# A decoder layer on one core: a few instructions reordered on four engines, and one load issued later

**Profiler page.** How to read it: one execution, slowest core, us unless ns; L and a number is a source line. 1 busy time by engine, 2 the same in 40 slices (tenths; PEclk the granted TensorE clock), 3 DMA queues, 4 the chain that set the end, 5 groups by cost and what they waited for, 6 DMA issues and landing times.

```text
span 126.2 us, 2099 instructions
## 1 busy us (share of the span) xinstructions
PE 115.7 (92%) x704; PEld 100.9 (80%) x704; DVE 89.9 (71%) x240; ACT 67.0 (53%) x134; POOL 69.1 (55%) x56
## 2 busy tenths in 40 slices
PE   6979997989899898799799999999999999999980
PEld 2345785979789888699699999889999999999750
DVE  0379979967998789722479975785877577676961
ACT  3258867787632443438596455446445644564600
POOL 2040778747738893880167280782999999030300
PEclk9999999999999999999999999999999999999999
DMA  3999993478453467507000008899024000000002
GB/s 84 283 279 310 314 256 69 131 155 252 154 168 93 108 223 234 223 5 249 0 0 0 8 5 272 287 359 385 25 62 192 0 0 3 0 0 0 3 0 73
DMA packets 8346, 16.61 MB, mean 132 GB/s; under 512 B 1432, under 2 KB 5840, under 8 KB 8208
## 3 DMA queue, kind: packets, MB, share of 16 engines
q1 hardware_dynamic: 7280, 15.03, 37.4%
q0 software_dynamic: 640, 1.15, 3.7%
q10 hardware_dynamic: 416, 0.31, 1.4%
HBM read 15.10 MB, written 1.39 MB: 131 GB/s over the span
## 4 chain that ended last, share of the span: by engine, by line
PE 67%; DVE 11%; DMA 9%; POOL 4%; issue 3%; ACT 2%; SPq 1%; DVEq 0%; ACTq 0%
PE bank L1065 15%; PE bank L1071 14%; PE bank L1066 14%; DMA arena<-mask 6%; PE bank L1040 6%; PE bank L1005 5%; PE bank L980 4%; POOL vt L369 3%; DMA vt<-ctx_rows,row_idx 3%; PE bank L1029 3%; PE bank L963 2%; PE bank L1017 2%; DVE found L601 1%; DVE xn L630 1%; DVE hl L810 1%
## 5 line engine op out<-in xcount | busy, mean ns | idle before, releaser
L565 ACT ACTIVATE sil<-bank 128x448 f32<-128x448 f32 x32 | 17.4, 545 | 24.4 <-PE bank L1071 24.3
L387 POOL TENSOR_TENSOR wlo<-raw,whi 128x1536 fp32r<-128x1536 f32 x8 | 28.3, 3534 | 3.4 <-DVE wi L853 3.0
L805 DVE TENSOR_TENSOR bank<-sil,bank 128x448 f32<-128x448 f32 x32 | 20.1, 628 | 13.4 <-ACT sil L565 12.2
L369 POOL DMA_INDIRECT vt<-ctx_rows,row_idx x20 | 20.1, 1006 | 13.7 <-DVE row_idx L603 8.5
L1065 PE MATMUL bank<-xnh,whi 128*128 128x448 f32 (+2 forms) x68 | 24.3, 357 | 0.0
L1066 PE MATMUL bank<-xnh,wlo 128*128 128x448 f32 (+2 forms) x68 | 24.1, 355 | 0.0
L1071 PE MATMUL bank<-xnl,whi 128*128 128x448 f32 (+2 forms) x68 | 24.1, 356 | 0.0
L810 DVE TENSOR_TENSOR hl<-bank,hh 128x448 fp32r<-128x448 f32 x32 | 19.8, 619 | 0.1
L572 ACT CAST hh<-bank 128x448 fp32r<-128x448 f32 x32 | 16.9, 527 | 0.5 <-DVE bank L805 0.4
L379 POOL CAST whi<-raw 128x1536 fp32r<-128x1536 f32 x6 | 8.8, 1469 | 9.0 <-DMA raw<-w_ffn 9.0
L1065 PEld LDWEIGHTS bank<-xnh,whi 128*128 128x128 f32 x68 | 12.8, 189 | 0.8
(11 more groups left out here) (136 smaller groups left out, 195.6 us busy)
## 6 DMA issues: line engine op xcount, KB each, us to landing
raw<-w_ffn SPq DMA_DIRECT2D x8, 768.0 KB, 4.6
arena<-mask SPq DMA_DIRECT2D x4, 656.2 KB, 10.0
wb<-weight_store SPq DMA_DIRECT2D x8, 224.0 KB, 5.8
row_store<-vt SPq DMA_DIRECT2D x4, 280.0 KB, 2.6
vg<-row_store SPq DMA_DIRECT2D x20, 56.0 KB, 2.4
wx<-w_x SPq DMA_DIRECT2D x1, 1024.0 KB, 12.5
wa<-w_attn SPq DMA_DIRECT2D x1, 384.0 KB, 5.6
vt<-ctx_rows,row_idx POOLq DMA_INDIRECT x20, 3.3
```

The costliest lines, as they stand in the source:

```text
L369: pool.indirect_dma_start(out=vt[:, b, k, :], out_offset=None, in_=ctx_rows, in_offset=bass.IndirectOffsetOnAxis(ap=row_idx[:, b, k:k + 1] ...
L387: pool.tensor_tensor(wlo[:, e % WS, :], raw[:, e % 2, :], whi[:, e % WS, :].bitcast(F32), ALU.subtract).then_inc(wlo_ready, 1)
L565: act.activation(sil[:, i % NS, :], UP1[i % 2][:, 0:NT], ACT.Silu).then_inc(sil_ready, 1)
L805: dve.tensor_tensor(u3, sil[:, i % NS, :], u3, ALU.mult).then_inc(gated_ready, 1)
```

**Timings so far.**

| what | value |
|---|---|
| median of 3 runs | 130.39 us (128.87, 130.39, 130.80) |
| the profiled execution | 128.06 us, span in the trace 126.2 us |
| PE busy | 115.7 us (92%) |
| DVE busy | 89.9 us (71%) |
| POOL busy | 69.1 us (55%) |
| ACT busy | 67.0 us (53%) |
| granted TensorE clock, mean | 0.999 |
| chain that ended last | PE 67%, DVE 11%, DMA 9%, POOL 4%, issue 3%, ACT 2% |

**Task.**

```python
x = x + attn(layernorm(x))       # 3 MLPs with Gelu give q, k, v; causal scores without softmax; a layernorm with ln_w, ln_b on its output
x = x + xattn(layernorm(x))      # per token: its first 5 marked rows of ctx, 8 heads, softmax over the 5 rows
x = x + ffn(layernorm(x))        # 8 experts, all computed, the best 2 of each token mixed
...
idxs = jnp.where(am_t != 0, jnp.arange(Vv), Vv)
padded = -jax.lax.top_k(-idxs, num_support)[0]     # the search: the first 5 marked positions
vg = vision_pad[jnp.arange(Bb)[:, None, None], padded]
```

**Patch.** It moves instructions in the lists of DVE, PE, ACT and POOL, and issues one load later; nothing is computed differently. POOL's sum waits for all of x to be normalised. The load of `row` is issued by ACT once x has arrived, and the load of `col` ahead of it. DVE searches the second block's mask behind the second normalisation of the first half. PE turns the gathered rows of blocks 0 and 1 later among the queries, with three filling products in place of two. DVE does the last softmax ahead of the normalisation of blocks 0 and 1, and PE turns these two blocks (`turn_blocks(0)`) behind the last two `weights_by_row`.

```diff
--- before.py
+++ after.py
@@ -270,7 +270,7 @@
 
         WARM_UP = 18
         FILL_OWN = 4
-        FILL_QUERIES = 2
+        FILL_QUERIES = 3
         WEIGHTS_AT = 6
         MIX_AT = [10, 11] + [FC * (e + 1) + LAG - 1 for e in range(2, E - 1)]
 
@@ -360,6 +360,7 @@
 
             pool.wait_ge(x_in, 16)
             pool.wait_ge(row_in, 16)
+            pool.wait_ge(xn_ready, NB)
             pool.tensor_tensor(xb[:, :, :], x_tok[:, :, :], row[:, 2, :].unsqueeze(1).broadcast_to([TB, NB, C]),
                                ALU.add).then_inc(xb_ready, 1)
             for j in range(NB * KS):
@@ -425,7 +426,6 @@
         @block.scalar
         def _(act):
             act.dma_start(cst[:, :], consts).then_inc(cst_in, 16)
-            act.dma_start(row[:, :, :], rows.partition_broadcast(TB)).then_inc(row_in, 16)
             act.dma_start(col[:, :], cols).then_inc(col_in, 16)
 
             def deviation(n, eps, scale, b0=0, b1=NB):
@@ -437,6 +437,8 @@
 
             act.wait_ge(zeros_ready, 1)
             act.activation(unused[:, 4:5], zeros[:, 0:1], ACT.Sqrt)
+            act.wait_ge(x_in, 16)
+            act.dma_start(row[:, :, :], rows.partition_broadcast(TB)).then_inc(row_in, 16)
             act.wait_ge(small_ready, 1)
             deviation(1, 0, 1.0)
             act.activation(unused[:, 0:1], zeros[:, 0:1], ACT.Gelu)
@@ -492,13 +494,14 @@
             deviation(4, 0, 1.0, *HALVES[1])
             head_weights(3)
             queries_channels_first(0)
+            queries(0)
+            queries(1)
+            deviation(5, 1, 1.0 + EPS, *HALVES[1])
             rows_channels_first(0)
-            deviation(5, 1, 1.0 + EPS, *HALVES[1])
-            for p in range(4):
-                queries(p)
+            queries(2)
+            queries(3)
             queries_channels_first(1)
             act.activation(unused[:, 1:2], zeros[:, 0:1], ACT.Exp)
-            rows_channels_first(1)
 
             def exponentials(n):
                 g = slice(CHUNKS[PIECES[n][0]][0], CHUNKS[PIECES[n][1] - 1][1])
@@ -530,6 +533,7 @@
             exponentials(0)
             queries(6)
             queries(7)
+            rows_channels_first(1)
             weights_by_row(0)
             weights_by_row(1)
             context(0)
@@ -547,9 +551,9 @@
             exponentials(3)
             context(4)
             context(5)
-            tokens_high(0)
             weights_by_row(6)
             weights_by_row(7)
+            tokens_high(0)
             context(6)
             context(7)
             tokens_high(1)
@@ -645,7 +649,6 @@
             dve.wait_ge(cst_in, 16)
             index_rows(0)
             mark_rows(1)
-            index_rows(1)
             for half, (b0, b1) in enumerate(HALVES):
                 dve.wait_ge(s_ps, half + 1)
                 dve.tensor_tensor(sT[:, b0:b1, :],
@@ -690,6 +693,7 @@
             variance(o_tok, *HALVES[1], n=4)
             inverse(3, *HALVES[0])
             normalise(xn, x1, *HALVES[0])
+            index_rows(1)
             own_centred(*HALVES[1])
             inverse(4, *HALVES[1])
             own_added(*HALVES[1])
@@ -786,9 +790,9 @@
                               ALU.subtract).then_inc(gate_split, 1)
             add_context(1)
             own_scores(*PIECES[3])
+            softmax(3)
             norm_context(0)
             norm_context(1)
-            softmax(3)
             tokens_low(0)
             add_context(2)
             norm_context(2)
@@ -968,7 +972,6 @@
             for n in range(4):
                 head_weights(n)
             turn_tokens(1, 0, *HALVES[0])
-            rows_channels_first(0)
             keep_warm(7, FILL_QUERIES)
 
             def queries(p):
@@ -1095,15 +1098,18 @@
 
             pe.wait_ge(wh_ready, 4)
             pe.wait_ge(xnT_ready, 2)
-            for p in range(4):
-                queries(p)
+            queries(0)
+            queries(1)
+            rows_channels_first(0)
+            queries(2)
+            queries(3)
             turn_tokens(1, 7, *HALVES[1])
             scores(0)
             scores(1)
-            rows_channels_first(1)
             pe.wait_ge(xnT_ready, 3)
             for p in range(4, 8):
                 queries(p)
+            rows_channels_first(1)
             weights_by_row(0)
             weights_by_row(1)
             scores(2)
@@ -1126,9 +1132,9 @@
             weights_by_row(5)
             context(4)
             context(5)
-            turn_blocks(0)
             weights_by_row(6)
             weights_by_row(7)
+            turn_blocks(0)
             output(2)
             context(6)
             logits(0)
```

**Estimate beforehand.** Before 53 us no engine bounds alone; from 59.6 us the experts' products run behind one another on PE, so the gain is their earlier start. Sum -0.2 - 0.4 = -0.6 us; predicted 129.7 us, range 128.2 to 131.4.

**Outcome.** The kernel now needs 8.2% more time.

The changed kernel took 141.68 us (median of 4 runs, 139.46 to 142.73), the one before 129.65 us beside it (128.87 to 130.80): ratio 1.082, 95% interval 1.061 to 1.104. The profiled execution after took 142.73 us, the longest of the four, span 140.9 us. The mean granted clock of single runs was 0.936 to 0.963 after and, in the later runs of the kernel before, 0.949 to 1.000, so part of the loss is time at a lower clock, and the times of one kernel scatter with it.

The account below looks back on a forecast made before the run.

Parts of the forecast that it names:

- The landing of the row vectors: Load of `row` ahead of PE's bias products: issued at 4.7 us instead of 1.2, estimated to land at about 8.4 us.
- worst case: Row vectors landing near 10.6 us: MLPs 1.8 us later, second half of the normalisation up to 3 us, about 132.0 us.
- The late part: Last softmax ahead of normalising blocks 0 and 1, turn moved too: output and last normalisations 0.3 to 0.5 us earlier.
- the start: From the normalisations of x to the MLPs: MLPs start 0.4 us earlier, not 0.8, because bias products wait for row vectors.
- POOL's sum moved: At the four normalisations of x, 2.08 us while POOL's sum ran: moving the sum should give back about 0.8 us.
- The moved search: Block 1's mask search between halves of the second normalisation: second half 1.2 us later; all up to 35 us, 0 to -0.3.
- about in time: Gathers of block 1, behind the moved search: they start 2.6 us later, still about in time.

**Why the prediction was wrong.**

It forecast 129.7 us, no difference clear of noise (its own sum, 130.39 less 0.6, is 129.8). The change cost 12.0 us by medians, for two reasons of about the same size, and a third small one: TensorE waited for a load that was issued later and landed much later still, and two short VectorE instructions were moved to where a long GpSimd instruction holds them up; behind both waits TensorE's clock halved. Put on the kernel before one by one, the late load of the row vectors alone took it from 130.05 to 136.24 us, the late reordering (last softmax ahead of two normalisations, with the turn of these blocks) from 129.28 to 135.63 us. What else was moved, with the loads and the normalisation in their old places, took 131.84 us. The three losses add up to 15.1 us by medians, the whole change lost 12.0; they need not add, since the runs behind each median spread over 3 to 5 us, and a shift of one part decides what the next one meets.

**The landing of the row vectors: the step that failed first.** The prediction took the load to land near 8.4 us, 3.7 us after its issue and so faster than the 5.9 us of before, and gave as its worst case 10.6 us, the 5.9 us of before counted from the later issue. It landed at 13.64 us, 9.3 us after its issue. When it was issued, the DMA engines were full with weights and masks that another queue had asked for earlier (share 0.94 to 1.10 from 4 to 16 us); in the kernel before it was issued at 1.16 us, when their share was still 0.16 (1 to 2 us). The same load took 5.7 to 5.9 us issued at 1.16 us, 8.4 and 7.3 us issued at 1.70 us behind the 3.5 KB load of the column vectors, and 9.2 to 9.7 us issued at 4.3 to 4.7 us. So later issue costs twice: the later start, and a longer way to the landing. How much of the longer landing is the small load ahead of it, and how much the fuller engines, was not parted for the late issue. The Trainium skill, "DMA: Bandwidth & Descriptors", section "Issuing engines are not separate DMA queues", says that DMAs of all issuing engines run on the same 16 DMA engines and interleave. The trace agrees: beside the other queue's loads, at a share of 0.94 to 1.10, this one took 9.3 us. The order of the two small loads is a trade of its own: with the row vectors first they landed at 7.1 us, but in one trace Gelu then waited for the column vectors until 11.57 us.

**The clock was left out of the sum.** While PE waited 5.61 us for the row vectors, the granted clock fell from 1.00 to 0.50 (2.4 to 1.2 GHz) and stayed there up to 17 us; the bias products took 2.05 us against 1.05 and the MLP products 3.37 against the 2.49 of the kernel before:

```profile
9.86 2.49 PE L917 MATMUL bank<-xnT,wa 128*128 128x448 f32 x6
```

With 14 filling products in that hole the clock stayed at 1.00, the MLPs started at about the same time, and the kernel took 139.99 us, 1.7 us less by the medians, with overlapping intervals. So of the first loss the wait is the larger part: the MLP products started 5.7 us later than before (15.52 against 9.86 us).

**The late part had the wrong sign.** The prediction gave 0.3 to 0.5 us of gain, because the last softmax no longer stood behind 0.60 us of normalisation. It assumed that the normalisation costs 0.60 us wherever it stands. At its new place POOL was subtracting an expert's weights for 3.47 us, and the two normalisations took 3.62 us; PE waited 2.88 us for them and ran at half clock from about 65 to 75 us. With this reordering alone in the kernel before, they took 3.97 us, and by the trace it cost 5.7 us, 6.4 by the medians. That the subtraction is the cause was shown by moving it only: with the late reordering kept and POOL held back by 0.5 us, the normalisations took 0.59 us, the clock stayed up, and the kernel took 129.31 us against 128.75, where the reordering alone had taken 135.63. The Trainium skill, "SBUF — State Buffer", section "SBUF: two separate sides", calls the port pair that VectorE shares with GpSimd "an exclusive lock", held for a whole instruction by whichever of the two engines starts first. The trace agrees: POOL's instruction started at 59.97 us, the first normalisation at 60.16, took 3.36 us and ended 0.08 us after POOL's; the second took 0.33 us. The prediction had the same fact in hand for the start, where it read the 2.08 us of the first normalisation as a collision with POOL's sum, and did not look at what POOL does at the new place. The trace of the kernel before shows it: the softmax's last step starts at 52.18 us and the subtraction at 52.45, just where a normalisation behind that softmax would fall.

```profile
52.18 0.81 DVE L747 TENSOR_TENSOR arena<-bank,cst 128x320 f32<-128x320 f32 x2
...
52.45 3.50 POOL L387 TENSOR_TENSOR wlo<-raw,whi 128x1536 fp32r<-128x1536 f32 x1
```

**POOL's sum moved: right.** The prediction took the slow normalisation of x for a clash with POOL's sum and put the gain at 0.8 us. It took 1.12 us instead of 2.08, a gain of 0.96. In the changed kernel nothing came of it, since PE waited for the row vectors; with the loads in their old places the MLP products began at 8.69 us instead of 9.86.

**The moved search: wrong in sign, small.** The prediction put the search, moved between the halves of the second normalisation, the moved turns and the start together at 0 to -0.3 us. With the loads and the normalisation as before, the rest took 131.84 us, 1.018 of before (1.010 to 1.026). The second half was normalised 1.3 us later, as forecast, but PE had nothing else left and waited for it; the gathers of block 1, called "about in time", left PE idle for 1.12 us. In the trace that made the kernel 0.8 us late near 50 us; the last turn was 3.9 us late, so most of the loss came behind it: the normalisation, at its old place in the list but later in time, now ran beside a POOL cast (1.85 us instead of 0.60), PE waited 2.18 us, and the clock fell to 0.50. That the 0.8 us brought this clash about is read from the one trace, and how the 0.8 us divide among what was moved was not tried.

**What to carry to other kernels.**

When a load is issued later, its time to landing must be taken from what the queues are moving at that later moment, not from the old landing time; if an in-order engine waits for it, price the wait and the half clock behind it. Before a VectorE tensor_scalar between SBUF tiles is moved, look at what GpSimd runs at the new place; the cheap repair is to hold GpSimd's long instruction back until the short one is through, which here turned a loss of 6 us into none. In a tightly packed list an idle stretch of a few us on TensorE can cost more than its length: 3.24 us of waiting for the normalisations came to 5.7 us in that trace.

**What the runs showed of the hardware.**

- A load of 3.5 KB, 28 bytes to a partition, was as slow as a large one: 8.8 to 9.8 us behind the 168 KB of the row vectors, and 4.7 to 5.2 us ahead of them. With it ahead of them, and they issued 0.54 us later, their landing took 7.3 and 8.4 us instead of 5.7 to 5.9.
- The granted clock fell to 0.50 behind idle stretches of TensorE of 2.0 to 6.2 us in these traces (2.04, 2.88, 3.24, 5.61 and 6.23 us among them), and the instructions behind them took up to twice as long (3.75 us against 2.00 for one block's output). The length of one stretch did not decide it: in two traces the clock fell with no idle stretch over 0.9 us in the 8 us ahead, and with 14 filling products in the wait for the row vectors it stayed at 1.00 over 3.41 us of idle time.
- Not every VectorE instruction stood still beside POOL's subtraction: the tensor_tensor that reads one operand from PSUM and one from SBUF took 0.38 us beside it in the kernel before and 0.39 us with POOL idle in the changed one.
- The mean granted clock of runs of the same kernel differed by up to 0.051: the kernel before took 128.1 to 128.8 us at 0.997 to 1.000 and 135.41 us at 0.949. With the normalisation put back in the changed kernel it was 0.940 to 0.975, and the runs took 136.99 and 142.7 to 144.2 us; four runs were too few there to tell a 3 us effect.
